# Scores of the first sequence from row quadrants of the projections, without a stacked layout

### What is the reference?

```python
x = x + attn0(layernorm(x))      # softmax attention, below
x = x + ffn0(layernorm(x))       # x @ W.T + pooled(x) @ disha
x = x + attn1(layernorm(x))      # linear attention, elu(q)+1, elu(k)+1
x = x + ffn1(layernorm(x))       # ternary weights, relu squared

def attn0(h):                    # 16 sequences, 16 heads of width 8
    q, k, v = heads(h @ Wq.T + bq), heads(h @ Wk.T + bk), heads(h @ Wv.T + bv)
    att = softmax(einsum('nhsd,nhtd->nhst', q, k) / sqrt(8))
    return merge(einsum('nhst,nhtd->nhsd', att, v)) @ Wp.T + bp
```

### What does the change do?

For the first sequence there is no stack any more. Its q and k stay in f32 with the features of 16 heads laid out so that a pair of heads lies in two different row quadrants (32 of the 128 rows each); k is kept in four masked copies. A maximum is one f32 product over 32 rows, for two heads at a time; a score is a bf16 product that lays down the negated maximum and an f32 product over 32 rows that is added to it. The maxima are turned in a wide layout that stays in SBUF, with no DMA. The second sequence keeps the stack; it projects with columns of its own order (a new input w5). Scores come 8 steps behind the maxima, not 13, and what runs beside the steps moves accordingly. The rounds of idle products go; two idle products over 512 columns come behind each of the first four pairs of maxima.

```diff
 GROUPS_PER_SEQ = H // GROUP
 PROBS_RING = 16
-LAG = 13
-SEND_AFTER = (1, 2, 4)
-DIRECT = 10
-MASKED_BY_DVE = 2
-MASKED_RING = 4
-
-
...
 WARM_UP_PROJECTION = 2
-FILL = 11
+FILL = 2
 PV_AFTER = (2, 4)
 
 
 
 
-BESIDE = [("split", 1), ("stack", 0), ("stack", 1), ("pooled", 0), ("consts", 0), ("centre", 0), ("centre", 1), ("lowrank", 0),
-          ("v", 1), ("scales", 0)]
-BESIDE_AT = (0, 0, 7, 0, 2, 6, 9, 11, 12, 18)
+BESIDE = [("pooled", 0), ("consts", 0), ("centre", 0), ("centre", 1), ("v", 1), ("lowrank", 0), ("scales", 0)]
+BESIDE_AT = (0, 0, 2, 3, 4, 4, 10)
 PREP = [("fc_raw", 0), ("fc_raw", 1), ("proj_turn", 0), ("proj_turn", 1), ("centre_fc", 0), ("centre_fc", 1)]
-PREP_AT = (45.5, 49.0, 51.0, 52.0, 52.0, 53.5)
-TAIL0_AT = (31.5, 32.5, 33.5, 34, 36, 39, 41, 43, 44, 45, 47.5, 50.5, 53.5, 53.5, 55.5, 56.5, 57.5,
-            58.5, 60, 60, 60)
+PREP_AT = (40.5, 43.5, 44.5, 45.5, 46.5, 47.5)
+TAIL0_AT = (31.5, 32.5, 33.5, 34, 35.5, 37.5, 38.5, 40.5, 41.5, 42.5, 43.5, 44.5, 45.5, 46.5, 47.5, 49.5, 50.5,
+            51, 52, 52.5, 53)
...
 
     last = N * H
     steps = [(None, None, [(name, n)]) for name, n in
-             [("warm_up", 0), ("stats", 0), ("apply", 0), ("stats", 1), ("qk", 0), ("apply", 1), ("direct", 0), ("split", 0),
-              ("qk", 1), ("v", 0)]]
+             [("warm_up", 0), ("stats", 0), ("apply", 0), ("stats", 1), ("qk", 0), ("apply", 1), ("direct", 0), ("qk", 1),
+              ("split", 1), ("v", 0)]]
     core = last + LAG
...
+        def quadrant(i):
+
+            _, j, half = head(i)
+            first = HALF * half + QUADRANT * (j // MASKS)
+            return slice(first, first + QUADRANT)
...
+            def split(_):
+                for part in range(3):
+                    write_parts(part)
+                sp.wait_ge(parts_out, 16 * PART_WRITES)
+                src = parts_dram.rearrange("g (d j h) a s -> a h (g d) j s", j=PAIRS, h=2)
                 for half in range(2):
                     rows = slice(half * HALF, half * HALF + ROWS)
-                    sp.dma_start(k_stack[n][rows, half], src[1, half]).then_inc(stack_in[n], 16)
-                    sp.dma_start(q_stack[n][rows], src[0, half]).then_inc(stack_in[n], 16)
+                    sp.dma_start(k_stack[rows, half], src[1, half]).then_inc(stack_in, 16)
+                    sp.dma_start(q_stack[rows], src[0, half]).then_inc(stack_in, 16)
...
-            def high_part(n):
-
-                for a, (mm, bias) in enumerate(((q_mm, "bq"), (k_mm, "bk"))):
-                    if n == 0 and a == 0:
-                        copy(parts[n][:, a, 0, :], q_direct[:, :], q_direct_done, 1, part_hi)
-                        continue
-                    act.wait_ge(mm, n + 1)
-                    if n == 0:
-                        act.wait_ge(k_masked_done, MASKED_BY_DVE)
-                    nc.scalar.activation(parts[n][:, a, 0, :], (q_bank, k_bank)[a][n][:, 0:S], ACT.Identity,
+            def mask_k(r):
+                act.wait_ge(masked_by_dve, 1)
+                act.wait_ge(bk_masked_done, 1)
+                nc.scalar.activation(k_masked[:, r, :], k_bank[0][:, 0:S], ACT.Identity, bias=bk_masked[:, r:r + 1],
+                                     scale=w1c("mask", MASKS)[:, r:r + 1]).then_inc(masked_by_act, 1)
+
+            def split(_):
+                mask_k(1)
+                for a, (mm, bias) in enumerate(((q_mm, "bq_wide"), (k_mm, "bk_wide"))):
+                    act.wait_ge(mm, N)
+                    nc.scalar.activation(parts[:, a, 0, :], (q_bank, k_bank)[a][1][:, 0:S], ACT.Identity,
                                          bias=w1c(bias, 1)).then_inc(part_hi, 1)
-
-            def middle_part(n):
+                mask_k(2)
                 for a in range(2):
-                    copy(parts[n][:, a, 1, :], rest[n][:, a, :], part_rest, 2 * n + a + 1, part_mid)
-
-            def mask_k(m):
-
-                if m >= MASKED_RING:
-                    act.wait_ge(max_mm, m - MASKED_RING + 1)
-                nc.scalar.activation(k_masked[:, m % MASKED_RING, :], k_bank[0][:, 0:S], ACT.Identity, bias=bk_masked[:, m:m + 1],
-                                     scale=w1c("head_mask", H)[:, m:m + 1]).then_inc(k_masked_done, 1)
-
-            def split(n):
-                high_part(n)
-                middle_part(n)
-                if n == 0:
-                    act.wait_ge(bk_masked_done, 1)
-                    act.wait_ge(part_rest, 2)
-                    for m in range(MASKED_BY_DVE, MASKED_RING - 1):
-                        mask_k(m)
+                    copy(parts[:, a, 1, :], rest[:, a, :], part_rest, a + 1, part_mid)
+                mask_k(3)
...
             def send_max(g):
-                copy(neg_maxT[:, g, :], turn_max_bank[0:4, 0:S].bitcast(BF16), max_turned, g + 1, maxT_done)
+                if g < GROUPS_PER_SEQ:
+                    copy(wide_maxT[:, g, :], turn_max_bank[:, 0:P].bitcast(BF16), max_turned, g + 1, maxT_done)
+                else:
+                    copy(neg_maxT[:, g - GROUPS_PER_SEQ, :], turn_max_bank[0:4, 0:S].bitcast(BF16), max_turned, g + 1, maxT_done)
...
@@ -693,15 +660,24 @@
             def group_max(g):
                 return neg_max[:, g, :, :].rearrange("p t (j h) -> p t j h", h=2)
 
+            def parts_of_max(g, a):
+                if g < GROUPS_PER_SEQ:
+                    rows = wide_parts[:, g, :, :].rearrange("p t (h c) -> p t h c", h=2)
+                    first = QUADRANT * (g // 2) + a
+                    return rows[:, :, :, first:first + 3:2].rearrange("p t h j -> p t j h")
+                return neg_max_parts[:, g - GROUPS_PER_SEQ, :, :, :, a]
...
-            def max_matmul(m, t):
-                n, j, half = head(m)
+            def max_bank_free(m):
+                if m >= RING:
+                    pe.wait_ge(max_done, m - RING + 1)
+
+            def score_bank_free(e):
+                if e >= RING:
+                    pe.wait_ge(exp_done, e - RING + 1)
+
+            def direct_max(m, t):
+
+                _, j, _ = head(m)
                 if t == 0:
+                    max_bank_free(m)
                     if m == 0:
                         pe.wait_ge(q_direct_done, 1)
-                    if m < DIRECT:
-                        pe.wait_ge(k_masked_done, m + 1)
-                    if m in (DIRECT, H):
-                        pe.wait_ge(stack_in[n], 16 * STACK_READS)
-                    if m >= RING:
-                        pe.wait_ge(max_done, m - RING + 1)
-                out_cols = max_bank[m % RING][:, tile_of(t, S)]
-                if m < DIRECT:
-                    return nc.tensor.matmul(out_cols, q_direct[:, tile_of(t)], k_masked[:, m % MASKED_RING, :], start=True, stop=True)
-                return nc.tensor.matmul(out_cols, q_stack[n][:, j, tile_of(t)], k_stack[n][:, half, j, :], start=True, stop=True)
-
-            def score_matmul(e, t):
-                n, j, half = head(e)
+                        pe.wait_ge(masked_by_dve, 1)
+                    elif m % 2 == 0 and j < MASKS:
+                        pe.wait_ge(masked_by_act, j)
+                rows = quadrant(m)
+                return nc.tensor.matmul(max_bank[m % RING][:, tile_of(t, S)], q_direct[rows, tile_of(t)], k_masked[rows, j % MASKS, :],
+                                        start=True, stop=True)
+
+            def neg_max_rows(e, t):
+
+                _, j, _ = head(e)
                 if t == 0:
-                    if e == 0:
-                        pe.wait_ge(part_rest, 2 * N)
-                        pe.wait_ge(centred_done, 2)
-                        pe.wait_ge(fbv_done, 1)
-                        pe.wait_ge(stack_in[0], 16 * STACK_READS)
+                    score_bank_free(e)
+                rows = quadrant(e)
+                nc.tensor.matmul(score_bank[e % RING][:, tile_of(t, S)], pair_rows[rows, j % 2, :], wide_maxT[rows, e // GROUP, :],
+                                 start=True, stop=False)
+
+            def direct_score(e, t):
+
+                _, j, _ = head(e)
+                rows = quadrant(e)
+                return nc.tensor.matmul(score_bank[e % RING][:, tile_of(t, S)], k_masked[rows, j % MASKS, tile_of(t)], q_direct[rows, :],
+                                        start=False, stop=True)
+
+            def direct_pair(m, e):
+
+                if e == 0:
+                    pe.wait_ge(part_rest, 2)
+                    pe.wait_ge(pair_rows_in, 16)
+                if e is not None and e % GROUP == 0:
+                    pe.wait_ge(maxT_done, e // GROUP + 1)
+                for t in range(TT):
+                    if m is not None:
+                        for i in (m, m + 1):
+                            ins = direct_max(i, t)
+                            if t == TT - 1:
+                                ins.then_inc(max_mm, 1)
+                    if e is not None:
+                        for i in (e, e + 1):
+                            neg_max_rows(i, t)
+                        for i in (e, e + 1):
```

(110 more changed lines are left out.)

129 lines of the change are left out of this document (60 added, 69 removed).

### What did one profiled run look like?

The page is one execution under the profiler, slowest core; times in us unless marked ns, Lnnn a source line. Parts: engine busy times, 40 slices in busy tenths (PEclk is TensorE's granted clock), DMA queues, the critical chain, the costliest instruction groups (busy, mean ns, idle before and its releaser), DMA issues.

```text
span 85.2 us, 2139 instructions; the slowest of 8 cores (84.2 to 85.2 us)
## 1 busy us (share of the span) xinstructions
PE 76.4 (90%) x593; PEld 50.7 (60%) x593; DVE 56.4 (66%) x181; ACT 41.8 (49%) x96; POOL 31.2 (37%) x54
## 2 busy tenths in 40 slices
PE   2999799899999989999998899999999799696970
PEld 1334498577798565555443456454788477594870
DVE  3245979794700898997887707347746989886770
ACT  0601388944100378757777395894234336502510
POOL 5433698990000000189999950342000342000000
PEclk9999999999999999999999999999999999999999
DMA  0889989996999900000000000000000000001001
GB/s 0 186 244 281 288 287 209 196 186 140 171 157 133 145 11 10 0 2 4 2 10 0 2 0 2 0 12 0 0 0 0 0 0 8 4 4 62 0 0 62
DMA packets 7883, 5.99 MB, mean 70 GB/s; under 512 B 520, under 2 KB 7336, under 8 KB 7864
## 3 DMA queue, kind: packets, MB, share of 16 engines
q1 hardware_dynamic: 7584, 5.52, 32.5%
q10 hardware_dynamic: 288, 0.34, 1.7%
HBM read 3.99 MB, written 1.84 MB: 68 GB/s over the span
## 4 chain that ended last, share of the span: by engine, by line
PE 66%; DVE 16%; issue 7%; DMA 3%; POOL 2%; ACT 1%; DVEq 1%; ACTq 0%; POOLq 0%
PE pv_bank L968 11%; PE score_bank L927 8%; PE max_bank L913 7%; PE max_bank L912 7%; PE score_bank L991 5%; DMA x_sb<-x 3%; PE max_bank L830 3%; PE turn_max_bank L953 3%; DVE neg_max L690 2%; PE max_bank L1084 2%; PE max_bank L1029 2%; POOL rstd_a L418 2%; DVE rest L662 1%; PE score_bank L1076 1%; PE score_bank L869 1%
## 5 line engine op out<-in xcount | busy, mean ns | idle before, releaser
L690 DVE TENSOR_REDUCE neg_max<-max_bank 128x2 f32<-128x512 f32 x32 | 21.3, 686 | 8.7 <-PE max_bank L913 6.3
L573 ACT ACTIVATE probs<-score_bank 128x512 f32<-128x512 f32 x32 | 17.9, 593 | 7.2 <-PE score_bank L927 7.1
L927 PE MATMUL score_bank<-q_stack,k_stack 128*128 128x256 bf16 x64 | 13.5, 273 | 0.1
L913 PE MATMUL max_bank<-k_stack,q_stack 128*128 128x256 bf16 x44 | 10.2, 275 | 0.1
L968 PE MATMUL pv_bank<-probs,v_hat 128*32 128x256 f32 x128 | 10.0, 390 | 0.1
L912 PE MATMUL max_bank<-k_masked,q_direct 128*128 128x256 f32 x40 | 9.5, 384 | 0.4 <-DVE neg_max L690 0.4
L912 PEld LDWEIGHTS max_bank<-k_masked,q_direct 128*128 128x128 f32 x40 | 7.4, 190 | 1.8 <-issue 0.8
L976 PE MATMUL max_bank<-blank 128*128 128x512 bf16 x15 | 6.3, 597 | 1.6 <-DVE blank L612 1.6
L508 ACT ACTIVATE neg_maxT<-turn_max_bank 4x512 bf16<-4x512 bf16 x8 | 4.6, 574 | 6.2 <-PE turn_max_bank L953 6.2
L927 PEld LDWEIGHTS score_bank<-q_stack,k_stack 128*128 128x128 bf16 x64 | 5.8, 98 | 2.5 <-issue 1.8
L913 PEld LDWEIGHTS max_bank<-k_stack,q_stack 128*128 128x128 bf16 x44 | 4.1, 97 | 4.5 <-issue 3.7
(11 more groups left out here) (228 smaller groups left out, 168.4 us busy)
## 6 DMA issues: line engine op xcount, KB each, us to landing
w_sb<-w SPq DMA_DIRECT2D x1, 904.0 KB, 8.9
qk_parts<-parts SPq DMA_DIRECT2D x4, 192.0 KB, 3.7
k_stack<-qk_parts SPq DMA_DIRECT2D x4, 192.0 KB
q_stack<-qk_parts SPq DMA_DIRECT2D x4, 192.0 KB
w_sb<-w SPq DMA_DIRECT2D x1, 512.0 KB, 6.7
qk_parts<-parts SPq DMA_DIRECT2D x4, 128.0 KB, 3.7
w_sb<-w ACTq DMA_DIRECT2D x1, 266.0 KB, 4.7
x_sb<-x SPq DMA_DIRECT2D x2, 128.0 KB, 3.5
```

The source lines that it names most:

```text
L573: nc.scalar.activation(probs[:, e % PROBS_RING, :], score_bank[e % RING][:, :], ACT.Exp, scale=SCALE).then_inc(exp_done, 1)
L690: nc.vector.tensor_reduce(neg_max[:, m // GROUP, :, m % GROUP], max_bank[m % RING][:, :].rearrange("p (t s) -> p t s", t=TT), AX.X, ALU.ma ...
L913: return nc.tensor.matmul(out_cols, q_stack[n][:, j, tile_of(t)], k_stack[n][:, half, j, :], start=True, stop=True)
L927: return nc.tensor.matmul(score_bank[e % RING][:, tile_of(t, S)], k_stack[n][:, half, j, tile_of(t)], q_stack[n][:, j, :], start=True, sto ...
```

### How long did it take before?

| | before |
|---|---|
| time, median of 3 (lowest to highest) | 87.21 us (87.02 to 88.04) |
| profiled execution | 86.73 us |
| span of the slowest core (all cores 84.2 to 85.2) | 85.2 us |
| busy: TensorE, VectorE, ScalarE, GpSimd | 76.4, 56.4, 41.8, 31.2 us |
| granted TensorE clock, all 40 slices | 0.9 or more |
| first product for a maximum (timeline) | 11.68 us |
| last score product on the chain, and the 8 products with v behind it | 56.09 and 56.31 us |

### What happened to the run time?

The edit cost 27.5% of the run time.

| | before | after |
|---|---|---|
| time, median of 4 runs each (lowest to highest) | 87.16 us (87.02 to 88.04) | 110.86 us (110.64 to 111.74) |
| ratio to before, 95% interval | | 1.2752 [1.2614, 1.289] |
| profiled execution | 86.73 us | 111.74 us |
| spans of the cores | 84.2 to 85.2 us | 95.2 to 110.2 us |

The forecast was 80.0 us.

The account below looks back on a forecast made before the run. Bound by when scores can start, then by TensorE: maxima to 20 us, quadrant heads to 34.5, stacked heads to 41.5, last scores to 48 instead of 56.9; 9 us saved, about 2 given back, net 7: 80.0 us, range 77.0 to 83.5.

Parts of the forecast that it names:

- the sum: The prediction's added times for maxima and scores, to the last scores at 48 us instead of 56.9.
- its way to end slower: Quadrant products with waits between pairs drop the clock to 1.2 GHz for 16 heads: 10 us added, 90 us; chance 0.04.
- 0.9 us a head for the 16 heads of the quadrant stage: First sequence's heads: a pair's products 1.1 us, with products with v (0.57 us) and turns near 1.8 us; ends at 34.5.
- Two f32 products side by side: Quadrant products of two heads: about 0.22 us together, since four quadrant products shared 0.22 us before.
- The first 8 maxima: Opening maxima: at VectorE's 0.69 us a head, with the other work there, to about 20 us.
- The next eight heads of the stack: Eight stacked heads after the quadrant stage: 0.88 us a head, from 34.5 to 41.5 us.
- the last scores: Last 8 scores: ScalarE's 0.6 us each, with pieces of tail 0 between them, from 41.5 to 48 us.
- About 2 us given back: Closing stretch: scores cover less of tail 0, so about 2 us more TensorE work falls there.
- The idle stretch: TensorE's idle products from 22.6 to 27.6 us, before the first score at 29.8: the change takes them off the path.

### Why was the prediction wrong?

The forecast was 80.0 us; the kernel takes 110.9, where the kernel before takes 87.2.

**The main cause is TensorE's clock, which the sum took as full throughout.** Before, it was granted at 1.00 from end to end. After, every core spends stretches at 0.50 (1.2 of 2.4 GHz); the slowest core, at 0.50 from about 13 to 44 us and again from 54 to 61, takes 110.2 us, while the one core that keeps the clock to 84 us takes 95.2 us with the same instructions. So 15 of the 25 us go with the clock. Four things act together:

- *A wait for new weights.* The second sequence's projection now needs a new input, w5, which was loaded last on its queue; TensorE stood still for 1.31 to 2.40 us, and three cores fell behind it, the three that ended last. With w5 loaded ahead of the large load w2, and nothing else changed, the kernel took 102.9 us, and no core fell there. The Trainium skill, "TensorE: Matmul & The Clock Gate", section "HAM oscillation — how this bites in real kernels", describes a kernel in which waits for a DMA put the clock back to its lower level; the waits there are longer than these, and here five of the eight cores held behind them.
- *A wait for VectorE between pairs of heads.* Two more cores fell at 29 to 31 us, behind 1.21 us in which TensorE waits for VectorE's copy of the maxima, and two fell at 23 to 25 us with TensorE busy on quadrant products. The core with the best clock had the same waits and held, and no run took this wait away alone, so that it sets a fall off is not shown.
- *Products over 32 rows.* The three cores that had fallen first stayed at 0.50 for 20 to 30 us, although TensorE was busy for 3.2 to 4.0 of every 4 us on the slowest. With products over 64 rows, each of two heads summed, four cores fell behind the same wait and all were back at 1.00 by 17 us. In bf16, mean clocks were 0.828 to 0.876 over 64 rows and 0.912 to 0.981 over 128, with the same list of instructions.
- *A copy that waits for GpSimd.* The small VectorE copy of the maxima, 0.17 us alone, took up to 3.2 us on six of eight cores, all of which had fallen before, as it waited for the ternary weights' work on GpSimd; TensorE stood still for 1.6 to 2.1 us behind it, and on five of those cores the clock fell again. Without the ternary work there was no such copy on any core, and no fall between 44 us and the closing stretch.

The prediction did name the fall of the clock, on quadrant products with waits between pairs, as its way to end slower, but gave it 4% and 10 us. Four cores fell in just that stage. It did not look at a new input's place on its queue, behind which the three slowest cores fell, nor at a copy that then meets GpSimd's work.

**The step that fails even at full clock: 0.9 us a head for the 16 heads of the quadrant stage.** Two f32 products side by side were priced at 0.22 us, from the rounds of idle products before, as if one round were one product on each quadrant. An f32 product is two passes of 0.215 us for 256 columns, which the page of before showed too: 22 instructions in a bank for 11 rounds. Side by side, two cost 0.43 us (from 33.08 to 33.51 us). On the core that keeps its clock, the stretch from the eighth to the 24th head of maxima took 19.9 us, not the 14.5 forecast. Its first 9.8 us are four pairs whose maxima and scores run on all four quadrants at once. That sharing was not counted either, so by luck such a pair's products took 1.2 to 1.6 us where the sum had 1.1; what the sum left out are waits for VectorE, 2.2 us in all. The other 10.1 us are four pairs of scores beside the maxima of eight heads of the second sequence, which come from the stack, with TensorE busy throughout: 1.1 us for the scores alone, 0.64 for the maxima of two such heads and 0.57 for the products with v make 2.3 us a pair ahead of the turns of the maxima, where the sum had 1.8 with them.

**The other terms, on that core.** The first 8 maxima took to 22.8 us, not 20, since TensorE waits 1.45 us for w5 and then 0.63 and 0.71 us for copies on ScalarE. The next eight heads of the stack took 9.3 us and not 7, and the last scores 7.9 and not 6.5: with the scores only 8 steps behind the maxima, each group of scores waits 0.5 to 1.1 us for its maxima rows, and pieces of the first sequence's tail lie between them. So the scores ended at 59.9 us, not 48: 2.8 + 5.4 + 2.3 + 1.4 = 11.9 us over the sum, and 3.0 us later than before.

**"About 2 us given back" at the end was 7.0.** From the last score's products with v to the end it is 35.3 us, where it was 28.3. It is not more work for TensorE, as the step had it (158 instructions against 152), but a lower clock there and longer waits: 33.2 us remain where idle products hold the clock, in a version with 128-row bf16 products. With those products, the scores 12 steps behind the maxima and the other pieces put back to nearly their places before, it is 28.3 us again, and cores that kept the clock ended at 85.5 us, level with the 85.2 of before. So on those cores the change wins nothing, though the clock and the closing stretch are as before.

**What held.** The idle stretch did go: the first score starts at 23.2 us on the core with the full clock, not 29.8, and no wait for the stack stands at the 16th head. Products over different quadrants do run side by side. Both were right, and neither made up for what they brought.

**What stays open.** Why one core falls and its neighbour doesn't, with the same instructions and the same waits, these runs don't say. Nor do they part the rows of a product from the heads summed in it, or say why 64 rows held the clock on all eight cores in f32 and lost it on all eight in bf16. Before, 5 us of idle products over 32 rows on all four quadrants at once kept 1.00 on every core. And whether the greater distance of the scores or the places of the other pieces shortened the closing stretch was not tried apart.

### What carries over to other kernels?

Before products are spread over row quadrants, ask what they do to the clock as well as to the array: here products over 32 rows left a busy TensorE at half its rate for 20 to 30 us, and waits of 1.3 to 2.4 us ahead of them brought three of eight cores there. Count passes, not products, in the rows that a price is taken from (instructions in a bank over rounds), since f32 has two. When a change moves a stage to another time, look at what its small copies and loads will now meet there: another engine's long work, or a longer queue.

### What was not expected of the hardware?

- A busy TensorE kept at the lower level: 4.00 of 4 us busy at a clock of 0.50, from 16 to 20 and from 28 to 32 us on products over 32 rows. With 64 rows it was back at 1.00 from 16 to 20 us, at 3.22 of 4 us busy.
- A VectorE copy of 128x8 elements that takes 3.11 us instead of 0.17, through several GpSimd instructions: it started at 49.65 us, under one that ended at 50.28, and ended only with the next two, at 52.76.
- The same program on eight cores with spans of 95.2 to 110.2 us in one execution, by the clock that each was granted.
